# The stage between the graph layer and the attention layer: weights loaded a stage earlier, roots as powers on GpSimd, scale and shift inside the silu, self scores through DRAM

**Profiler page.** The page is one execution under the profiler, slowest core; times in us unless marked ns, Lnnn a source line. Parts: engine busy times, 40 slices in busy tenths (PEclk is TensorE's granted clock), DMA queues, the critical chain, the costliest instruction groups (busy, mean ns, idle before and its releaser), DMA issues. The chain is left out here.

```text
span 7975.9 us, 177077 instructions
## 1 busy us (share of the span) xinstructions
PE 5896.9 (74%) x42482; PEld 4516.0 (57%) x42482; DVE 4762.5 (60%) x12693; ACT 2844.7 (36%) x6715; POOL 3962.7 (50%) x3976
## 2 busy tenths in 40 slices
PE   3777777777777777785777775777887777788775
PEld 3666666666666666643666663555555555555454
DVE  4565665666665656574555555566666665666667
ACT  1343333344333333312222223333333333333335
POOL 3555555555554554304555551555555555555552
PEclk7898998999998989996778886888888888878886
DMA  5343443344343433331111111111211111212121
GB/s 142 104 107 101 104 105 102 104 107 106 102 106 96 107 101 101 83 103 38 40 38 40 41 38 29 38 39 39 39 39 39 39 37 39 40 39 40 38 40 43
DMA packets 667245, 544.72 MB, mean 68 GB/s; under 512 B 365794, under 2 KB 544171, under 8 KB 666853
## 3 DMA queue, kind: packets, MB, share of 16 engines
q0 software_dynamic: 126336, 262.13, 14.1%
q1 hardware_dynamic: 415050, 163.69, 8.5%
q10 hardware_dynamic: 125724, 117.57, 5.7%
HBM read 517.22 MB, written 25.61 MB: 68 GB/s over the span
## 5 line engine op out<-in xcount | busy, mean ns | idle before, releaser
L559 POOL DMA_INDIRECT G<-Atab,ms x1616 | 1676.4, 1037 | 1578.9 <-DVE EE L585 841.9
L1766 POOL DMA_INDIRECT Gt<-TAB,metat x1632 | 1576.6, 966 | 1432.1 <-DMA ad<-ADT 551.8
L1256 POOL DMA_INDIRECT Gc<-XS,metac x672 | 643.4, 957 | 563.9 <-PE Sc L1426 276.5
L585 DVE TENSOR_TENSOR EE<-Z,G 128x512 f32<-128x512 f32 x404 | 278.4, 689 | 743.3 <-remote 583.6
L740 PE MATMUL TT<-ident,SN 128*128 128x128 f32 x404 | 137.3, 340 | 736.4 <-ACT SN L681 639.2
L663 ACT COPY BS<-BK 128x512 f32<-128x512 f32 x808 | 471.1, 583 | 286.9 <-remote 145.9
L1401 ACT COPY acc<-CP 128x300 f32<-128x300 f32 x630 | 261.4, 428 | 865.8 <-PE CP L1439 457.2
L1912 ACT COPY P<-PT 128x512 f32<-128x512 f32 x408 | 237.8, 583 | 926.8 <-remote 581.4
L1439 PE MATMUL CP<-O 128*128 128x300 bf16 x1260 | 325.6, 348 | 309.9 <-issue 131.7
L752 PE MATMUL BK<-ident,ST 128*128 128x128 f32 x3232 | 532.2, 290 | 30.1 <-issue 23.9
L1970 PE MATMUL SR<-P,Gt 128*128 128x128 f32 x3264 | 535.4, 311 | 25.6 <-issue 25.5
(11 more groups left out here) (291 smaller groups left out, 13524.8 us busy)
## 6 DMA issues: line engine op xcount, KB each, us to landing
mm<-MM ACTq DMA_DIRECT2D x404, 256.0 KB
ZR<-in_eft SPq DMA_DIRECT2D x404, 128.0 KB
dstb<-DF SPq DMA_DIRECT2D x404, 128.0 KB
Gt<-TAB,metat POOLq DMA_INDIRECT x1632
G<-Atab,ms POOLq DMA_INDIRECT x1616
ad<-ADT SPq DMA_DIRECT2D x816, 0.2 KB
WB<-Btab SPq DMA_DIRECT2D x404, 32.0 KB
Gc<-XS,metac POOLq DMA_INDIRECT x672
```

The costliest lines, as they stand in the source:

```text
L559: e.indirect_dma_start(G[:, k, s, :], None, Atab, bass.IndirectOffsetOnAxis(ap=ms[:, k, s:s + 1], axis=0)).then_inc(l_g[k], 16)
L1256: e.indirect_dma_start(G[:, k, s, :], None, XS, bass.IndirectOffsetOnAxis(ap=meta[:, k, s:s + 1], axis=0)).then_inc(l_g[k], 16)
L1766: e.indirect_dma_start(G[:, k, s, :], None, TAB, bass.IndirectOffsetOnAxis(ap=meta[:, k, s:s + 1], axis=0)).then_inc(l_g[k], 16)
```

**Timings so far.**

| | before |
| --- | --- |
| time, median of 3 runs | 7956.58 us (7934.0 to 7961.61) |
| the profiled execution: its own time / its span | 7977.87 us / 7975.9 us |
| TensorE busy | 5896.9 us (74%) |
| VectorE busy | 4762.5 us (60%) |
| GpSimd busy | 3962.7 us (50%) |
| ScalarE busy | 2844.7 us (36%) |
| mean granted TensorE clock | 0.847 |
| the changed stage: last work of the stage ahead to first of the stage behind | 4813.3 to 4950.85 us |

**Reference program.**

```python
h = _gcn_conv(x, src, dst, gcn_w, gcn_b, num_nodes)       # ... @ W, scaled, + b
h = _silu(_layernorm(h, ln_gamma, ln_beta))
# in _gat_conv:
h = (x @ W).reshape(num_nodes, heads, C)
a_src = jnp.sum(h * att_src, axis=-1)
a_dst = jnp.sum(h * att_dst, axis=-1)
e = a_src[src] + a_dst[dst]
e = jnp.where(e > 0, e, NEG_SLOPE * e)
m = jax.ops.segment_max(e, dst, num_segments=num_nodes)
ex = jnp.exp(e - m[dst])
```

**Patch.** Seven small weight loads move from the start of `phase_gcn` to the start of `phase_sum`. In `phase_gcn` the reciprocal root of the variance becomes a power of -0.5 on GpSimd; the mean and that factor are applied by ScalarE's Identity in place of two VectorE passes; the rows are transposed before the silu, and gamma and beta, now one number for each partition, become scale and bias of the silu, which writes both copies of `h`. One matmul for each 128 nodes, against the identity matrix with the four score columns beside it, gives the rows of the table and the scores together. The self score is worked out on 128 partitions, stored to a DRAM tensor LSD and loaded back as a row; GpSimd writes the row of ones in pieces. The transposes and the score matmuls have two PSUM buffers each. SyncE issues the stores. `phase_gat` waits for the self scores before VectorE starts. The diff, without most of the semaphore declarations:

```diff
--- before.py
+++ after.py
@@ -125,6 +125,7 @@
...
@@ -400,8 +403,14 @@
         phase_n1(nc, d, locals())
         if upto < 3:
             return
-        phase_sum(nc, d, locals())
-        phase_gcn(nc, d, locals())
+        with ExitStack() as mid:
+            gw = sbt(mid, "gw", [128, 128])
+            gwT = sbt(mid, "gwT", [128, 2, 128])
+            at = sbt(mid, "at", [128, 2, 2])
+            gb = sbt(mid, "gb", [128, 128])
+            gc = sbt(mid, "gc", [128, 2])
+            phase_sum(nc, d, locals())
+            phase_gcn(nc, d, locals())
         if upto < 5:
             return
         phase_gat(nc, d, locals())
@@ -1216,6 +1225,14 @@
         def _(e):
             e.dma_start(rr[:, :], RPD[0:(NW + 1) * WD].rearrange("(a w k) -> a w k", a=1, k=WD)[:, :, 0],
                         allow_slow_non_contiguous=True).then_inc(l_rr, 16)
+            e.dma_start(v["gw"][:, :], d["gcnw"]).then_inc(v["l_gw"], 16)
+            e.dma_start(v["gwT"][:, :, :], d["gatwT"].rearrange("(h c) f -> c h f", h=2)).then_inc(v["l_gw"], 16)
+            e.dma_start(v["at"][:, 0, :], d["atts"]).then_inc(v["l_gw"], 16)
+            e.dma_start(v["at"][:, 1, :], d["attd"]).then_inc(v["l_gw"], 16)
+            e.dma_start(v["gb"][:, :], d["gcnb"].partition_broadcast(128)).then_inc(v["l_gw"], 16)
+            for k, t in enumerate(("gamma", "beta")):
+                e.dma_start(v["gc"][:, k:k + 1], d[t].rearrange("(p o) -> p o", o=1),
+                            allow_slow_non_contiguous=True).then_inc(v["l_gw"], 16)
             e.wait_ge(s_jt, 1)
             j0 = entry0(e)
 
@@ -1473,42 +1490,43 @@
 
 
     sem, sbt, pst = v["sem"], v["sbt"], v["pst"]
...
-        tt = sbt(ph, "tt", [128, 2, 4, 128])
-        zz = sbt(ph, "zz", [128, 2, 4, 128])
-        ts = sbt(ph, "ts", [128, 4, 4, 130])
-        adt = sbt(ph, "adt", [128, 4, 4, 2])
-        bn = sbt(ph, "bn2", [128, 4, 6])
-        mv = sbt(ph, "mv2", [128, 2, 4, 2])
-        rs = sbt(ph, "rs2", [128, 2, 4])
-        lr = sbt(ph, "lr", [1, 2, 512])
+        T = acc[:, 0, :]
+        RI = sbt(ph, "RI", [128, 132])
+        mv = sbt(ph, "mv2", [128, NB, 2])
+        ve = sbt(ph, "ve2", [128, NB])
+        rs = sbt(ph, "rs2", [128, NB])
+        nm = sbt(ph, "nm2", [128, NB])
+        mh = sbt(ph, "mh2", [128, 4])
+        bn = sbt(ph, "bn2", [128, 2, 4, 6])
+        ts = sbt(ph, "ts", [128, 4, 4, 132])
+        lw = sbt(ph, "lw", [128, 2, 4, 2])
+        ls = sbt(ph, "ls", [128, 4, 4, 2])
+        du = sbt(ph, "du", [1, 1])
         Q = [pst(ph, f"Q{k}", [128, 512]) for k in range(2)]
-        HT = pst(ph, "HT", [128, 512])
-        AB = pst(ph, "AB", [128, 512])
-        LR = [pst(ph, f"LR{k}", [128, 512]) for k in range(2)]
-        PV = AB[:, 500:504]
-        w = sem("m_w")
+        HT = [pst(ph, f"HT{k}", [128, 512]) for k in range(2)]
+        TT = [[pst(ph, f"TT{k}{p}", [128, 512]) for p in range(2)] for k in range(2)]
...
@@ -1518,20 +1536,43 @@
 
         @blk.sync
         def _(e):
-            e.dma_start(gw[:, :], d["gcnw"]).then_inc(w, 16)
-            e.dma_start(gwT[:, :, :], d["gatwT"].rearrange("(h c) f -> c h f", h=2)).then_inc(w, 16)
-            e.dma_start(at[:, 0, :], d["atts"]).then_inc(w, 16)
-            e.dma_start(at[:, 1, :], d["attd"]).then_inc(w, 16)
-            for k, t in enumerate(("gcnb", "gamma", "beta")):
-                e.dma_start(gb[:, k, :], d[t].partition_broadcast(128)).then_inc(w, 16)
+            def store(g):
+                c, n, nb = cols(g)
+                q = g % 4
+                e.wait_ge(s_c, g + 1)
+                e.dma_start(TAB[c, :].rearrange("(b p) f -> p b f", p=128), ts[:, q, 0:nb, 0:130]).then_inc(s_o[q], 16)
+                e.dma_start(ADT[c, :].rearrange("(b p) f -> p b f", p=128), ts[:, q, 0:nb, 130:132]).then_inc(s_o[q], 16)
+                e.wait_ge(s_ls, g + 1)
+                for h in range(2):
+                    e.dma_start(LSD[h, c].rearrange("(b p) -> p b", p=128), ls[:, q, 0:nb, h],
+                                allow_slow_non_contiguous=True).then_inc(s_o[q], 16)
+
+            def scores(g):
+                c = cols(g)[0]
+                e.wait_ge(s_o[g % 4], 64 * (g // 4 + 1))
+                e.dma_start(acc[0:1, 3:5, c], LSD[:, c].rearrange("(a h) n -> a h n", a=1)).then_inc(l_ls, 16)
+
+            steps(NG, [(0, store), (2, scores)])
+
+        @blk.gpsimd
+        def _(e):
+            e.memset(mh[:, :], -0.5).then_inc(s_one, 1)
+
+            def power(g):
+                c, n, nb = cols(g)
+                o = c.start // 128
+                e.wait_ge(s_var, g + 1)
+                e.wait_ge(s_one, g + 1)
+                e.tensor_tensor(rs[:, o:o + nb], ve[:, o:o + nb], mh[:, 0:nb], ALU.pow).then_inc(s_rs, 1)
+                e.wait_ge(s_rs, g + 1)
+                e.memset(acc[32:33, 3:5, c], 1.0).then_inc(s_one, 1)
+
+            steps(NG, [(0, power)])
+            e.wait_ge(s_one, NG + 1)
 
         @blk.tensor
         def _(e):
-            e.wait_ge(w, 112)
-            for h in range(2):
-                for k in range(2):
-                    mm = e.matmul(PV[:, 2 * k + h:2 * k + h + 1], gwT[:, h, :], at[:, k, h:h + 1], start=True, stop=True)
-            mm.then_inc(s_pv, 1)
+            e.wait_ge(l_gw, 112)
 
             def q(g):
                 c, n, nb = cols(g)
@@ -1544,38 +1585,43 @@
 
             def t(g):
                 c, n, nb = cols(g)
-                e.wait_ge(s_h, g + 1)
-                if g >= 1:
-                    e.wait_ge(s_c1, g)
+                e.wait_ge(s_z, g + 1)
+                if g >= 2:
+                    e.wait_ge(s_h2, g - 1)
                 for b in range(nb):
-                    mm = e.transpose(HT[:, b * 128:(b + 1) * 128], ts[:, g % 4, b, 0:128], ident[:, :])
+                    mm = e.transpose(HT[g % 2][:, b * 128:(b + 1) * 128], T[:, c.start + b * 128:c.start + (b + 1) * 128],
+                                     ident[:, :])
                 mm.then_inc(s_t, 1)
 
             def a(g):
                 c, n, nb = cols(g)
-                e.wait_ge(s_c1, g + 1)
+                e.wait_ge(s_h1, g + 1)
                 e.wait_ge(s_vv, 1)
-                if g >= 1:
-                    e.wait_ge(s_g, g)
+                if g >= 2:
+                    e.wait_ge(s_c, g - 1)
                 for b in range(nb):
-                    e.matmul(AB[:, b * 4:b * 4 + 4], acc[:, 1, c.start + b * 128:c.start + (b + 1) * 128],
-                             vv[:, 0:2, :].rearrange("p k h -> p (k h)"), start=True, stop=True)
-                for h in range(2):
-                    mm = e.matmul(LR[h][0:1, 0:n], vv[:, 2, h:h + 1], acc[:, 1, c], start=True, stop=True)
+                    mm = e.matmul(TT[g % 2][b // 2][:, (b % 2) * 132:(b % 2) * 132 + 132],
+                                  acc[:, 1, c.start + b * 128:c.start + (b + 1) * 128], RI[:, :], start=True, stop=True)
                 mm.then_inc(s_ab, 1)
 
-            steps(NG, [(0, q), (2, t), (3, a)])
+            q(0)
+            q(1)
+            for h in range(2):
+                for k in range(2):
+                    mm = e.matmul(TT[0][0][:, 2 * k + h:2 * k + h + 1], gwT[:, h, :], at[:, k, h:h + 1], start=True, stop=True)
+            mm.then_inc(s_pv, 1)
+
+            def later(g):
+                if g >= 2:
+                    q(g)
+
+            steps(NG, [(0, later), (2, t), (3, a)])
 
         @blk.vector
         def _(e):
             ch = Chain(e, s_v)
-            e.wait_ge(w, 112)
-            ch(e.memset(acc[32:33, 3:5, :], 1.0))
-            e.wait_ge(s_pv, 1)
-            ch(e.tensor_copy(vv[:, 0:2, :].rearrange("p k h -> p (k h)"), PV[:, :]))
-            ch.sync()
-            ch(e.tensor_tensor(vv[:, 2, :], vv[:, 0, :], vv[:, 1, :], ALU.add))
-            ch.raises(s_vv)
+            ch(e.tensor_copy(RI[:, 0:128], ident[:, :]))
+            e.wait_ge(l_gw, 112)
 
             def f1(g):
                 c, n, nb = cols(g)
@@ -1583,93 +1629,82 @@
                 e.wait_ge(s_q, g + 1)
                 for b in range(nb):
                     o = c.start // 128 + b
-                    ch(e.scalar_tensor_tensor(tt[:, q, b, :], Q[q][:, b * 128:(b + 1) * 128], dinv[:, o:o + 1],
-                                              gb[:, 0, :], ALU.mult, ALU.add))
-                ch.sync()
+                    ch(e.scalar_tensor_tensor(T[:, o * 128:(o + 1) * 128], Q[q][:, b * 128:(b + 1) * 128], dinv[:, o:o + 1],
+                                              gb[:, :], ALU.mult, ALU.add))
+                ch.raises(s_f1)
                 for b in range(nb):
-                    ch(e.bn_stats(bn[:, b, :], tt[:, q, b, :]))
+                    o = c.start // 128 + b
+                    ch(e.bn_stats(bn[:, q, b, :], T[:, o * 128:(o + 1) * 128]))
                 ch.sync()
                 for b in range(nb):
-                    ch(e.bn_aggr(mv[:, q, b, :], bn[:, b, :]))
-                ch.sync()
```

(221 more changed lines are left out.)

**Effect.** The edit hardly moved the run time (+0.46%).

The change made the kernel slower: 7983.75 us, median of 42 runs, against 7947.11 us, median of 42 runs of the kernel before. The ratio is 1.0046 with a 95% interval of 1.0034 to 1.0058, which is 37 us (27 to 46). The profiled execution spans 8033.8 us, and 7975.9 us before.

What follows compares the result with a forecast made beforehand. The stage between graph and attention layers counts in full, its body bound by TensorE and a ring of silu, score matmul, copy. 17 + 42 - 5 = 54, say 58 us with the drain: 7956.6 becomes 7898 us, range 7875 to 7925.

Steps and rivals of the forecast that it cites:

- two more scattered stores per group, a read back through DRAM and a deeper pipeline: Costs the change adds in the stage between graph and attention layers, forecast to give back some 5 us.
- The tail: End of the stage: added stores, read back through DRAM and deeper pipeline give back some 5 us of the saving.
- The head: Start of the stage: early weights and ones on GpSimd start TensorE about 6 us, VectorE about 17 us sooner; 17 counted.
- The body: The stage's 13 groups: 4.5 us each in place of 8.0, set by TensorE and a new ring; twelve periods save 42 us.
- the drain: Shorter drain of the stage: a little more saving, taking the sum from 54 to say 58 us.
- VectorE's two passes that go: In each group of the body, VectorE loses two passes of 1.4 us.
- The rival: 1024 four-byte writes per group, or GpSimd's power, take 8 us or more: about 7965 us; within 0.5% 0.13, slower 0.03.

**Why the prediction was wrong.**

It forecast 7898 us, 0.6% to 0.7% faster; the kernel took 7983.75 us, 0.46% slower.

- **The main cause, and the step that failed: the stores of the self scores.** The forecast put "two more scattered stores per group, a read back through DRAM and a deeper pipeline" at some 5 us, with no working for it. They cost 85 us of the stage (156.8 us with them, 71.5 us without), and 75 us by the times: without that path the same kernel has a ratio of 0.9952 to the old one, with it 1.0046. The two stores write one self score per packet, 4 bytes to each of 1,024 places a group. DMA packets in the stage rose from 14,352 to 26,482, and the mean time of a packet from 18 to 78 ns; the share of the 16 DMA engines rose from 11.9% to 82.3%. The four-byte packets themselves took 56 ns in the mean, and the 520-byte packets of the table of rows, which did not change, went from 29 to 161 ns. A price for the new packets alone would have missed this second part.
- **How that reached the compute engines.** The store tile has four slots, each freed when its group's stores have landed. Stores of the tables that landed in 3.4 us (TAB) and 5.0 us (ADT) landed in 11.7 and 14.5 us, so ScalarE stood 62.2 us before its copies into the tile. While slots were free, groups came 3.4 to 4.6 us apart; from the fifth on 10.4 us apart. The mean of both is 8.7 us, in place of 7.9 us before and of the 4.5 us of the forecast.
- **Shown from the other side.** The old kernel with two such stores a group added, and its slots waiting for them, was 100 us slower (ratio 1.0126), its stage 75 us longer, though they went by a queue that was idle.
- **Number or width: open.** With the same bytes as 512 packets of 8 bytes in place of 1,024 of 4, the stage fell to 86.0 us (ratio 0.9965). So the bytes do not set the cost. Whether it is that there are half as many packets, or that each is 8 bytes wide, or how near their places in DRAM lie to each other, no run tells: none has 512 packets of 4 bytes or 1,024 of 8 a group. The Trainium skill, "DMA: Bandwidth & Descriptors", section "Specifications", says that transfers below 512 bytes are not at line rate because they are read, modified and written. The trace agrees in direction, with 23 GB/s at an 82% share over the stage, and shows in addition that packets of the same kind and size take several times as long in one kernel as in another. Why, no run here shows.
- **One queue for all stores cost a part.** The forecast did not price the move of the tables' stores from ScalarE's queue to SyncE's. With them put back, the stage took 131.4 us in place of 156.8 us and the ratio was 1.0008 in place of 1.0046. The section "Issuing engines are not separate DMA queues" of the same page of the Trainium skill says that issuing from several engines saves only the issue's own time, usually small. Here 25 us of stage were saved. Single issues were long, up to 8.86 us with one queue, but with two queues one still took up to 10.7 us on SyncE, so how the 25 us come about is not shown. TAB's stores still took 13.5 us to land.
- **The tail.** It was put inside the 5 us. From the last work on the scores to the next stage it took 31 us, where the old kernel took 5 us: the last stores are issued and land, and the loads wait for them.
- **What was right.** The head: TensorE starts 6 us sooner and VectorE's first pass 18 us sooner, as forecast (6 and 17 us). The body: without the scores' path groups are 3.8 to 4.2 us apart against a forecast of 4.5 us. But this is partly luck. ScalarE sets the pace, busy 21.31 of 24 us or 3.6 us a group, where the forecast had 3.0 us for it and gave the pace to TensorE. GpSimd's power (1.01 us) and memset (0.94 us) hide. All of this is worth 67 us of stage, where the forecast had 17 for the head, 42 for the body and some 4 for the drain. By the times it is only 38 us, a kernel of about 7909 us, inside the range of 7875 to 7925.
- **A misread term without effect.** VectorE's two passes that go were put at 1.4 us a group each, four times the mean duration of one; these overlap, and by their busy time (14.3 us for 50 tiles, four to a group) it is 1.1 us. VectorE did not set the pace.
- **The rival was named, and priced too low.** "1024 four-byte writes per group ... take as long as the old period of 8 us or more" is what happened. It was put at about 7965 us, 8 us slower than before; measured are 37 us slower. The chance of 3% stood for "slower by over 0.5%"; both 7965 us and the measured 0.46% fall under "within 0.5%", which had 13%. No row shown before the forecast had a four-byte store to DRAM, so nothing bounded its price.
- **What stays open.** The times lie 37 us apart (27 to 46), the stages in the traces 18 us, and the rest is not placed. Other kernels have such a rest too: without the scores' path the stage is 67 us shorter and the time 38 us; in the old kernel with the two stores added the stage is 75 us longer and the time 100 us; with the new stage run twice the stages are 177 us longer and the time 161 us. It is not the old stage being shorter without the profiler (a second old stage added 136 us, 138.5 in the trace), nor the new DRAM tensor (ratio 0.9995 with it alone in the old kernel). Putting the seven weight loads back, without the scores' path, gave 0.9934 where early loads had given 0.9952, with overlapping intervals. The phases with unchanged code vary by more than the missing 18 us from one trace to another: the first edge phase ended 3419 to 3489 us after the start, the attention phase took 2875 to 2962 us. So one trace of each kernel cannot place 18 us.

**What to carry to other kernels.**

Look at the DMA packets of a store and not only at its bytes, and do not charge a new small packet at what the old ones cost on idle DMA engines: 1,024 four-byte packets for each group of a body that needs 4 us turned a stage that moves 3.5 MB into one bound by DMA, and the packets beside them lost more time by it (780 us of DMA-engine time those of 520 bytes, 161 us those of 8) than the new ones took (759 us). Where a value per partition has to become a row by way of DRAM, store it in as few and as wide packets as the layout allows; half as many of twice the width returned 71 of 85 us of stage. Keeping that step on the chip, as the old kernel does with one-row matmuls, was not run beside the rest of this change. When a change takes work off three engines at once, look first at what it puts on the one resource that was idle before.

**What the runs showed of the hardware that was not expected.**

- Two stores of 512 four-byte packets for each group, on an otherwise idle queue, slowed the stores on the other queue from 3.4 to 14.0 us to landing (260 KB) and from 5.0 to 19.6 us (4 KB).
- The time of a packet is not a constant: a 520-byte packet of the same store took 29 ns in the old stage, 39 ns with the faster body and no self scores, 109 ns with 6,660 packets added and 161 ns with 13,266; an 8-byte one 7, 15, 23 and 40 ns.
- A single issue of a store held SyncE for up to 8.86 us, where the first ones took 0.4 to 0.5 us.
- ScalarE's Identity with a scale and a bias for each partition took 0.49 us for 128x128, where its silu took 0.79 us for 128x512: four such activations, 1.65 us together, cost more than twice one large one over as many elements.
